# Subtracting the low half of an expert's weights in two short bursts on VectorE, with half of the work on GpSimd

## The chip, the cores and the metric

The kernel runs on one core of a Trainium2 chip. The metric is device microseconds of one execution of the whole program, the median of several. TensorE (PE) multiplies, VectorE (DVE) and ScalarE (ACT) work on tiles in SBUF and PSUM, GpSimd (POOL) issues the gathers and scatters by index and does some arithmetic, SyncE (SP) issues most plain transfers.

## The reference

The program computes a graph attention layer over 3125 nodes and 53125 edges, and then a mixture of eight experts over the nodes. Only the second part is touched by the change:

```python
logits = flat @ router_w.T
probs = softmax(logits); topk_probs, topk_idx = top_k(probs, 2)   # normalised to a sum of 1
h1 = einsum('nc,ehc->neh', flat, w1)
h3 = einsum('nc,ehc->neh', flat, w3)
h = silu(h1) * h3
y = einsum('neh,ech->nec', h, w2)
out = einsum('ne,nec->nc', gates, y)                              # gates: topk_probs at topk_idx
```

There are 256 channels, 682 hidden units and 8 experts; each node goes to 2 of them. All is float32.

## The kernel before, in words

The graph layer and the routing fill the first 630 us or so. Then comes the expert stage: the 6250 pairs of a node and its expert are sorted by expert and padded to 56 slots of 128 rows, about seven slots for each expert in turn. For each slot, GpSimd gathers 128 rows (L884), PE transposes them (L1169) and multiplies them by w1 and w3 of the slot's expert in two column halves (L1445), ScalarE applies silu (L1138, L1151), VectorE multiplies the two (L2041 for the first half, L2047 and L2049 for the second), PE transposes the result (L1479) and multiplies it by w2 (L1491, L1498), VectorE scales it with the gate (L2086, L2089; this is called the gated product here), and GpSimd adds it to the output rows (L877).

PE multiplies float32 numbers as a sum of a high and a low part. So each operand exists twice: the high part is what is left after a copy into the reduced format, and the low part is the number less the high part. For the rows and the hidden tile, ScalarE makes the high part (L1131; L1144 and L1145) and VectorE the low one (L2058; L2069 and L2072). In the product with w2, L1491 takes the high part of the hidden tile and L1498 the low part.

The weights of an expert lie in 4264 columns: w1, w3 and, from column 2728 on, w2. They too are split: ScalarE copies them to the high part in two pieces (L551), and the low part is a subtraction (L560, called the split here) that VectorE does for piece 0 and GpSimd for piece 1. Piece 0 has 2842 columns, piece 1 has 1422. Experts 0 and 1 are split ahead of the loop, expert 0 on VectorE alone and expert 1 on GpSimd alone. Experts 2 to 7 are split inside the loop, each in one slot, some four slots before its first use. Which slot that is depends on the routing, so it stands in a table (split_both), and in every slot from the third on each engine reads the table and branches over the split if the entry is 0.

The order of work on each engine is written out as a list of stages with lags, one turn for each slot:

```python
run(dve, SLOTS, RING, 1, [(2, hidT_low), (1, hid_first), (0, xT_low), (1, hid_second), (2, gated),
                          (0, lo_piece)])
```

So VectorE does, in a turn: the low part of the hidden tile of two slots ago (L2069, L2072), the first half of the hidden product (L2041), the low part of the rows (L2058), the second half (L2047, L2049), the gated product of two slots ago and, if the table says so, its piece of the split. GpSimd does a gather, an add, and its piece. An instruction waits on its own engine for semaphores, and all behind it on that engine waits too. The gated product waits for PE (y_psum) and for the add of two slots earlier (y_added); L1491 of the next slot waits for the gated product (y_ready); L1498 waits for L2072 (hidT_lo_ready). The first use of an expert on PE waits for both of its low pieces (lo_split).

Of the kernel before, what the change touches and what calls it, by code (L numbers as in the profile page):

```python
# [38 lines left out]
RING = 4  # L39
# [31 lines left out]
W1_AT, W3_AT, W2_AT = 0, KC * H, 2 * KC * H  # L71
WE = W2_AT + NH * C
RAW = 3
PIECES = ((0, 2 * WE // 3), (2 * WE // 3, WE))
CHUNKS = [(i * WE // 8, (i + 1) * WE // 8) for i in range(8)]
SLOTS = (2 * N + E * (P - 1)) // P
DUMP = NP
# [28 lines left out]
def build(nc, x, src, src_batch, dst, dst_by_edge, dst_ends, mark_rows, wt, w_func, w_func_t, w_self_t, att_nodes, att_edge,  # L106
          router, experts, out):
    fp32, i32, fp16, fp32r = mybir.dt.float32, mybir.dt.int32, mybir.dt.float16, mybir.dt.float32r
    ALU, ACT, AX = mybir.AluOpType, mybir.ActivationFunctionType, mybir.AxisListType
# [4 lines left out]
    with ExitStack() as ctx:  # L114
        def sb(name, shape, dt=fp32):
            return ctx.enter_context(nc.sbuf_tensor(name, shape, dt))

        def sem(name):
            return ctx.enter_context(nc.semaphore(name))
# [5 lines left out]
        split_w = sb("split_w", [P, 4 * WE], fp32r)  # L125
# [28 lines left out]
        split_both = sb("split_both", [1, SLOTS], i32)  # L154
# [93 lines left out]
        Wf = W[:, :, :].rearrange("p e w -> p (e w)")  # L248
# [167 lines left out]
        hi_split = sem("hi_split")  # L416
        lo_split = [sem(f"lo_split{p}") for p in range(2)]
# [74 lines left out]
        def run(eng, total, ring, peel, stages):  # L492

            def turn(r, k):
                for lag, stage in stages:
                    q, kk = divmod(k - lag, ring)
                    t = r * ring + (k - lag)
                    if isinstance(t, int) and not 0 <= t < total:  # L500
                        continue
                    stage(t, kk, r + q)
            rounds, rest = divmod(total, ring)
            for r in range(peel):
                for k in range(ring):
                    turn(r, k)
            if peel < rounds:
                with eng.Fori(peel, rounds) as r:
                    for k in range(ring):
                        turn(r, k)  # L510
            for k in range(rest + max(lag for lag, _ in stages)):
                turn(rounds + k // ring, k % ring)
# [5 lines left out]
        def held(eng):  # L518


            eng.sem_inc(passed[str(eng.engine)], 1)
# [16 lines left out]
        def old_max(s):  # L538
            return scal[:, bass.ds(s // GROUPS * 3 + 2, 1)]

        def raw(e, piece):
            a, b = PIECES[piece]
            return Wf[:, bass.ds((e % RAW) * WE + a, b - a)]

        def split(e, part, piece):
            a, b = PIECES[piece]
            return split_w[:, bass.ds((e % 2) * (2 * WE) + (part * WE + a), b - a)]

        def split_hi(eng, e):
            for piece in range(2):  # L550
                nc.scalar.activation(split(e, 0, piece), raw(e, piece), ACT.Copy).then_inc(hi_split, 1)  # L551

        def split_lo(eng, v, e, piece):
            eng.wait_ge(hi_split, 2 * e + (1 + piece))
            if not isinstance(e, int):
                eng.wait_ge(lo_split[piece], e)
                held(eng)
            else:
                eng.wait_ge(lo_split[piece], e)
            v.tensor_tensor(split(e, 1, piece), raw(e, piece), split(e, 0, piece).bitcast(fp32), ALU.subtract)\  # L560
                .then_inc(lo_split[piece], 1)
# [12 lines left out]
        def early_route(t):  # L574

            for b, (lo, hi) in enumerate(ROUTES[:-1]):
                i = t - BATCH * (hi - 1)
                if 0 <= i < 9 + CHUNKS_OF[b]:
                    return b, i
            return None, None  # L580

        def split_named(eng, table, t, work):

            e = eng.value_load(table[0:1, bass.ds(t, 1)], min_val=0, max_val=E - 1)
            with eng.If(e > 0):
                work(e)
# [317 lines left out]
        def _(act):  # L904
# [112 lines left out]
            def in_order():  # L1017
# [5 lines left out]
                def route(t, k, r):  # L1023
                    b, i = early_route(t)
                    if i == 1:
                        exp_of(b)
# [480 lines left out]
        def _(dve):  # L1507
            v = nc.vector
# [563 lines left out]
                v.tensor_tensor(low, ps[7][HALF_P:P, P:2 * P], low.bitcast(fp32), ALU.subtract)\  # L2072
                    .then_inc(hidT_lo_ready, 1)

            def lo_piece(t, k, r):
                if isinstance(t, int) and t < 2:
                    return
                split_named(dve, split_both, t, lambda e: split_lo(dve, v, e, 0))

            def gated(t, k, r):  # L2080
                e = dve.value_load(expert_of[0:1, bass.ds(t, 1)], min_val=0, max_val=E - 1)
                dve.wait_ge(y_psum, t + 1)
                if at_least(t, 2):
# [5 lines left out]
                v.scalar_tensor_tensor(y_out[:, k % 2, :], ps[5][:, 0:C], xg_flat[:, bass.ds(e, 1)], y_part[:, :],  # L2089
                                       ALU.mult, ALU.add).then_inc(y_ready, 1)  # L2090

            run(dve, SLOTS, RING, 1, [(2, hidT_low), (1, hid_first), (0, xT_low), (1, hid_second), (2, gated),
                                      (0, lo_piece)])


# [52 lines left out]
```

## Time and profile before

| what | value |
|---|---|
| median of three runs | 1036.96 us (1035.76 to 1038.64) |
| profiled execution | 1035.33 us |
| its span | 1033.5 us |
| busy over the span: PE, DVE, ACT, POOL | 840.7, 630.6, 454.5, 590.7 us |
| granted TensorE clock, mean of the span | 0.918 |

The profile shows one execution. Times are microseconds from the start of the span; durations of single instructions are often given in ns. Idle time stands in brackets behind an instruction, with what ended it; "issue" there means that the engine waited for nothing that the profile shows. A name with q behind the engine (DVEq) is the engine's sequencer: reading a register from memory, adding registers, branching.

### The profile page before, as it was taken

How to read it: one execution, taken by the hardware profiler on the slowest of the kernel's cores; microseconds unless marked ns; L12 is line 12 of the kernel's file. 1: busy time of each engine (PE TensorE's matmuls, PEld its weight loads, DVE VectorE, ACT ScalarE, POOL GpSimd, SP SyncE). 2: the span in 40 equal slices, each digit the busy share in tenths (PEclk: the TensorE clock that was granted, in tenths of full speed). 3: DMA queues.
4: the chain of work that ended last, by engine and by line, in shares of the span. 5: the costliest groups of instructions: out<-in, count | busy, mean ns of one | idle time of the engine just before them, and what ended most of it. 6: DMA issues, size and time to landing. Idle time of an engine off the chain costs nothing.

```text
span 1033.5 us, 19169 instructions
## 1 busy us (share of the span) xinstructions
PE 840.7 (81%) x4512; PEld 701.0 (68%) x4513; DVE 630.6 (61%) x2235; ACT 454.5 (44%) x1066; POOL 590.7 (57%) x554
## 2 busy tenths in 40 slices
PE   7936869855875777777567968999999999999995
PEld 7803445544654566565456856898988989898994
DVE  6444555655665677766577869556566555656553
ACT  4323243464566446545644842343424343343331
POOL 1277777777777777777777002636356353535332
PEclk9967989987888788888878989999999999999998
DMA  7577666555555555555554244544343422222221
GB/s 249 174 247 250 203 190 190 139 175 183 147 136 141 135 150 137 140 147 135 142 150 130 63 141 141 122 91 90 71 102 68 113 36 41 41 39 36 39 41 21
DMA packets 81158, 128.87 MB, mean 125 GB/s; under 512 B 21372, under 2 KB 56705, under 8 KB 80593
## 3 DMA queue, kind: packets, MB, share of 16 engines
q0 software_dynamic: 30720, 69.90, 28.8%
q1 hardware_dynamic: 43161, 51.59, 16.3%
q10 hardware_dynamic: 7200, 6.56, 1.9%
q8 instruction: 23, 0.38, 0.2%
q14 instruction: 54, 0.44, 0.1%
HBM read 106.86 MB, written 17.86 MB: 121 GB/s over the span
## 4 chain that ended last, share of the span: by engine, by line
PE 60%; DVE 14%; DMA 10%; issue 7%; POOL 6%; DVEq 2%; ACT 0%; SPq 0%; POOLq 0%; ACTq 0%
PE bank L1445 20%; PE bank L1382 12%; DMA early<-ztab,early 7%; PE bank L1491 7%; POOL early L837 6%; PE bank L1343 4%; PE bank L1479 3%; PE bank L1498 3%; PE bank L1169 2%; DVE acc L1918 2%; PE bank L1185 2%; PE bank L1251 2%; PE bank L1254 2%; PE bank L1222 1%; DVE early L1861 1%
## 5 line engine op out<-in xcount | busy, mean ns | idle before, releaser
L837 POOL DMA_INDIRECT early<-ztab,early x416 | 397.4, 955 | 167.0 <-issue 125.0
L1445 PE MATMUL bank<-split_w,operands 128*128 x1344 | 247.4, 327 | 2.4 <-issue 1.9
L1382 PE MATMUL bank<-early,W 128*128 128x258 f32 x832 | 228.4, 425 | 6.4 <-DVE W L1895 6.1
L1445 PEld LDWEIGHTS bank<-split_w,operands 128*128 128x128 f32 x1344 | 210.0, 189 | 7.6 <-issue 5.5
L1382 PEld LDWEIGHTS bank<-early,W 128*128 128x128 f32 x832 | 168.2, 212 | 52.7 <-issue 23.9
L884 POOL DMA_INDIRECT xg<-ttab,slot_rows x56 | 58.3, 1040 | 225.6 <-DVE late L2089 153.4
L1058 ACT ACTIVATE W<-early 128x128 f32<-128x128 f32 x208 | 91.0, 484 | 125.3 <-PE bank L1382 122.0
L1343 PE MATMUL bank<-ident,early 128*16 128x128 f32 x104 | 23.6, 372 | 130.3 <-DVE early L1878 130.1
L877 POOL DMA_INDIRECT out_rows<-late,slot_rows x56 | 103.1, 1841 | 36.1 <-issue 15.4
L1343 PEld LDWEIGHTS bank<-ident,early 128*16 128x16 f32 x104 | 10.2, 118 | 141.8 <-DVE early L1878 138.7
L1138 ACT ACTIVATE late<-bank 128x384 f32<-128x384 f32 x56 | 27.3, 488 | 178.9 <-PE bank L1445 173.5
L1491 PE MATMUL bank<-split_w,operands 128*128 x336 | 96.8, 396 | 2.9 <-ACT operands L1145 2.8
L2069 DVE TENSOR_TENSOR operands<-bank,operands 128x512 fp32r<-128x512 f32 x112 | 49.7, 486 | 69.8 <-ACT operands L1144 69.8
L1047 ACT ACTIVATE early<-iota_row,W 128x128 f32<-128x128 f32 x208 | 70.6, 388 | 0.0
L2086 DVE TENSOR_SCALAR late<-bank,xg 128x256 f32<-128x256 f32 x56 | 27.1, 485 | 70.1 <-PE bank L1491 35.7
L1849 DVE TENSOR_TENSOR early<-edge_sb,early 128x4 f32<-128x4 f32 x104 | 16.6, 159 | 86.3 <-DMA early<-ztab,early 70.8
L1491 PEld LDWEIGHTS bank<-split_w,operands 128*128 128x128 f32 x336 | 60.4, 188 | 11.2 <-issue 3.8
L1222 PE MATMUL bank<-W,xg 128*32 128x512 f32 (+2 forms) x104 | 51.9, 632 | 18.1 <-issue 9.5
L1918 DVE SCALAR_TENSOR_TENSOR acc<-bank,W,acc 128x258 f32 x104 | 45.9, 482 | 30.8 <-issue 18.7
L1895 DVE TENSOR_SCALAR W<-iota_row,W,early 128x128 f32<-128x128 f32 x208 | 63.6, 351 | 0.2 <-issue 0.2
L1843 DVE TENSOR_TENSOR_SCAN W<-W,bank 16x512 f32<-16x512 f32 x26 | 31.4, 1208 | 40.5 <-PE bank L1343 40.5
L1034 ACT ACTIVATE early<-bank 128x32 f32<-128x32 f32 x26 | 5.1, 197 | 109.1 <-PE bank L1356 109.1
(243 smaller groups left out, 1412.4 us busy)
## 6 DMA issues: line engine op xcount, KB each, us to landing
W<-in_wt SPq DMA_DIRECT2D x26, 512.0 KB, 4.8
W<-in_experts SPq DMA_DIRECT2D x40, 266.5 KB
early<-ztab,early POOLq DMA_INDIRECT x416, 2.9
W<-in_experts SPq DMA_DIRECT2D x3, 2132.0 KB
early<-in_x SPq DMA_DIRECT2D x26, 128.0 KB, 2.2
early<-ztab SPq DMA_DIRECT2D x25, 128.0 KB
early<-late SPq DMA_DIRECT2D x25, 128.0 KB
out_rows<-early ACTq DMA_DIRECT2D x25, 128.0 KB, 1.8
```

Source lines behind the costliest of these rows:

```text
L837: nc.gpsimd.indirect_dma_start(out=zg[:, k * KG + c, :], out_offset=None, in_=ztab, in_offset=bass.IndirectOffsetOnAxis(ap=src_here[:, k / ...
L877: nc.gpsimd.indirect_dma_start(out=out, out_offset=bass.IndirectOffsetOnAxis(ap=slot_rows[:, 2 * t + 1:2 * t + 2], axis=0), in_=y_out[:, k ...
L884: nc.gpsimd.indirect_dma_start(out=xg[:, k, :], out_offset=None, in_=ttab, in_offset=bass.IndirectOffsetOnAxis(ap=slot_rows[:, 2 * t:2 * t ...
L1047: last = nc.scalar.activation(dist[:, k % 2, c * P:(c + 1) * P], iota_row[:, :], ACT.Abs, bias=dst_at[:, cols(t * KG + c, 1)], scale=-1.0)
L1058: last = nc.scalar.activation(prob_hot[:, k % 3, c * P:(c + 1) * P], dist[:, k % 2, c * P:(c + 1) * P], ACT.Relu, bias=prob[:, at:at + 1], ...
L1222: last = mm(ps[1][0:end - first, 0:G], att_pad[:, GROUPS - 2 - g:GROUPS - 2 - g + end - first], vec_in[:, n % W_RING, m * G:(m + 1) * G], ...
L1343: last = mm(ps[0][0:BC, i * P:(i + 1) * P], e_ring[:, at + lo:at + lo + BC], order[:, :], start=True, stop=True)
L1382: last = mm(ps[2 + k // 2 % 2][:, 0:ZR], prob_hot[:, k % 3, c * P:(c + 1) * P], zg[:, k * KG + c, :], start=(k % 2 == 0 and c == 0), stop= ...
L1445: last = mm(bank[:, 0:n], x[:, (k % 2 * KC + c) * P:(k % 2 * KC + c + 1) * P], split_w[:, bass.ds(at + (part + w + c * H), n)], start=(i = ...
L1491: return mm(ps[5][:, 0:2 * C].rearrange("p (b c) -> p b c", c=C), hidT_hi[:, i * P:(i + 1) * P], split_pairs[:, bass.ds(two, 2), W2_AT + i ...
L1895: last = v.tensor_scalar(prob_hot[:, k % 3, c * P:(c + 1) * P], iota_row[:, :], dst_at[:, cols(t * KG + c, 1)], prob[:, at:at + 1], ALU.is ...
L1918: v.scalar_tensor_tensor(acc[:, bass.ds(to, ZR)], ps[2 + k // 2 % 2][:, 0:ZR], of[:, cols(t - 1, 1)], acc[:, bass.ds(to, ZR)], ALU.mult, A ...
```

## The change

The weights of experts 1 to 7 are cut into two equal pieces of 2132 columns. GpSimd's piece 1 in the loop has 2132 columns. VectorE's piece 0 is done in two bursts of 1066 columns: the first ahead of the gated product, the second behind it. Each burst reads the table and branches for itself; the first waits for the high part (hi_split), and the second reports the piece as done (lo_split). Expert 0 is cut where w2 begins, at column 2728, in place of 2842.

```diff
--- before.py
+++ after.py
@@ -71,7 +71,9 @@
 W1_AT, W3_AT, W2_AT = 0, KC * H, 2 * KC * H
 WE = W2_AT + NH * C
 RAW = 3
-PIECES = ((0, 2 * WE // 3), (2 * WE // 3, WE))
+BURSTS = ((0, WE // 4), (WE // 4, WE // 2))
+FIRST_PIECES = ((0, W2_AT), (W2_AT, WE))
+PIECES = ((0, WE // 2), (WE // 2, WE))
 CHUNKS = [(i * WE // 8, (i + 1) * WE // 8) for i in range(8)]
 SLOTS = (2 * N + E * (P - 1)) // P
 DUMP = NP
@@ -538,12 +540,16 @@
         def old_max(s):
             return scal[:, bass.ds(s // GROUPS * 3 + 2, 1)]
 
+        def piece_of(e, piece):
+
+            return FIRST_PIECES[piece] if isinstance(e, int) and e == 0 else PIECES[piece]
+
         def raw(e, piece):
-            a, b = PIECES[piece]
+            a, b = piece_of(e, piece)
             return Wf[:, bass.ds((e % RAW) * WE + a, b - a)]
 
         def split(e, part, piece):
-            a, b = PIECES[piece]
+            a, b = piece_of(e, piece)
             return split_w[:, bass.ds((e % 2) * (2 * WE) + (part * WE + a), b - a)]
 
         def split_hi(eng, e):
@@ -578,6 +584,12 @@
                 if 0 <= i < 9 + CHUNKS_OF[b]:
                     return b, i
             return None, None
+
+        def split_lo_part(v, e, part):
+            a, b = BURSTS[part]
+            low = split_w[:, bass.ds((e % 2) * (2 * WE) + (WE + a), b - a)]
+            high = split_w[:, bass.ds((e % 2) * (2 * WE) + a, b - a)]
+            return v.tensor_tensor(low, Wf[:, bass.ds((e % RAW) * WE + a, b - a)], high.bitcast(fp32), ALU.subtract)
 
         def split_named(eng, table, t, work):
 
@@ -2072,10 +2084,20 @@
                 v.tensor_tensor(low, ps[7][HALF_P:P, P:2 * P], low.bitcast(fp32), ALU.subtract)\
                     .then_inc(hidT_lo_ready, 1)
 
-            def lo_piece(t, k, r):
+            def lo_burst(t, k, r):
                 if isinstance(t, int) and t < 2:
                     return
-                split_named(dve, split_both, t, lambda e: split_lo(dve, v, e, 0))
+
+                def work(e):
+                    dve.wait_ge(hi_split, 2 * e + 1)
+                    dve.wait_ge(lo_split[0], e)
+                    split_lo_part(v, e, 0)
+                split_named(dve, split_both, t, work)
+
+            def lo_rest(t, k, r):
+                if isinstance(t, int) and t < 2:
+                    return
+                split_named(dve, split_both, t, lambda e: split_lo_part(v, e, 1).then_inc(lo_split[0], 1))
 
             def gated(t, k, r):
                 e = dve.value_load(expert_of[0:1, bass.ds(t, 1)], min_val=0, max_val=E - 1)
@@ -2089,8 +2111,8 @@
                 v.scalar_tensor_tensor(y_out[:, k % 2, :], ps[5][:, 0:C], xg_flat[:, bass.ds(e, 1)], y_part[:, :],
                                        ALU.mult, ALU.add).then_inc(y_ready, 1)
 
-            run(dve, SLOTS, RING, 1, [(2, hidT_low), (1, hid_first), (0, xT_low), (1, hid_second), (2, gated),
-                                      (0, lo_piece)])
+            run(dve, SLOTS, RING, 1, [(2, hidT_low), (1, hid_first), (0, xT_low), (1, hid_second), (0, lo_burst),
+                                      (2, gated), (0, lo_rest)])
 
 
 def kernel(x, src, dst, edge_attr_64, node_vec1, L0_gnn_W_self, L0_gnn_W_func, L0_gnn_W_att,
```

On VectorE, in a turn of the loop before, from the wait ahead of the gated product to the next hidden tile:

```order
L2086 ISA [waits y_added]
L2086 TENSOR_SCALAR late<-bank,xg 128x256
L2089 SCALAR_TENSOR_TENSOR late<-bank,xg,late 128x256 [waits y_half]
L584 ISA
L584 TENSOR_LOAD split_both
L584 ISA x2
L585 COMPARE_AND_BRANCH
L554 ISA
L560 ISA [waits hi_split,lo_split0]
L560 ISA
L560 TENSOR_TENSOR split_w<-W,split_w 128x2842
L585 UNCONDITIONAL_BRANCH
```

The one piece of 2842 columns stands behind both steps of the product. In the changed kernel, whose lines have moved, the same engine and turn, from the last hidden product (L2061, which was L2049) to the read ahead of the gated product:

```order
L2061 TENSOR_TENSOR late<-late,bank 128x298
L596 ISA
L596 TENSOR_LOAD split_both
L596 ISA x2
L597 COMPARE_AND_BRANCH
L2092 ISA
L592 ISA [waits lo_split0,hi_split]
L592 ISA
L592 TENSOR_TENSOR split_w<-W,split_w 128x1066
L597 UNCONDITIONAL_BRANCH
L2103 ISA
L2103 TENSOR_LOAD expert_of
```

A read, a branch and the first burst now stand ahead of the read of expert_of, which belongs to the gated product. Further on in the same turn, the two steps of the product (L2108 and L2111, which were L2086 and L2089) and what follows:

```order
L2108 TENSOR_SCALAR late<-bank,xg 128x256
L2111 SCALAR_TENSOR_TENSOR late<-bank,xg,late 128x256 [waits y_half]
L596 TENSOR_LOAD split_both
L596 ISA x2
L597 COMPARE_AND_BRANCH
L592 ISA x2
L592 REGISTER_ALU
L592 TENSOR_TENSOR split_w<-W,split_w 128x1066
L597 UNCONDITIONAL_BRANCH
L2079 ISA [waits y_psum]
L2081 TENSOR_TENSOR operands<-bank,operands 128x512 [waits hidT_hi_ready]
```

The second burst has the place of the old piece, with no wait of its own ahead of it. The first step of the next hidden tile (L2081, which was L2069) follows it as it followed the old piece.

## Rows read from the trace of the kernel before

**Rows 1.** Stretches: start:end, us, busy us and count by engine, clock, DMA.
```profile
681.84:688.47 6.63, 6.63 (x45) 6.28 (x44) 3.54 (x10) 2.17 (x5) 2.58 (x2) 1.00 0.40 82
...
701.81:709.83 8.02, 7.15 (x46) 6.18 (x45) 6.29 (x15) 2.17 (x5) 7.56 (x4) 1.00 0.31 59
...
sum 48.07, PE 43.00 PEld 37.29 DVE 37.02 ACT 13.01 POOL 45.29; mean PE 7.17 PEld 6.22 DVE 6.17 ACT 2.17 POOL 7.55
```

**Rows 2.** Waits, 640 us to the end: us in total, times, longest.
```profile
PE bank L1498 <- DVE operands L2072: 3.2, 6, 0.6
```

**Rows 3.** Order of time on PE: start, us, instruction, [idle before].
```profile
681.84 1.33 PE L1491 MATMUL bank<-split_w,operands 128*128 x5
683.01 0.74 PE L1498 MATMUL bank<-split_w,operands 128*128 x5
...
683.83 1.21 PE L1445 MATMUL bank<-split_w,operands 128*128 x6
...
703.78 0.86 PE L1498 MATMUL bank<-split_w,operands 128*128 x5 [0.64 <-DVE operands L2072]
...
705.10 1.31 PE L1445 MATMUL bank<-split_w,operands 128*128 x6 [0.23 <-issue]
```

**Rows 4.** Order of time on VectorE: an ordinary product, then the first split.
```profile
690.89 0.48 DVE L2086 TENSOR_SCALAR late<-bank,xg 128x256 f32<-128x256 f32 x1 [1.58 <-PE bank L1491]
...
696.59 0.46 DVE L2049 TENSOR_TENSOR late<-late,bank 128x298 f32<-128x298 f32 x1
697.53 0.49 DVE L2086 TENSOR_SCALAR late<-bank,xg 128x256 f32<-128x256 f32 x1 [0.49 <-PE bank L1491]
698.06 0.48 DVE L2089 SCALAR_TENSOR_TENSOR late<-bank,xg,late 128x256 f32<-128x256 f32 x1
699.50 3.12 DVE L560 TENSOR_TENSOR split_w<-W,split_w  x1 [0.96 <-issue]
702.53 0.89 DVE L2069 TENSOR_TENSOR operands<-bank,operands 128x512 fp32r<-128x512 f32 x2
703.43 0.29 DVE L2072 TENSOR_TENSOR operands<-bank,operands 64x128 fp32r<-64x128 f32 x1
```

**Rows 5.** Groups by form, the split: count, busy us, mean ns, idle before.
```profile
L560 POOL TENSOR_TENSOR split_w<-W,split_w x6 | 22.9, 3819 | 0.0
...
L560 DVE TENSOR_TENSOR split_w<-W,split_w x6 | 18.7, 3121 | 5.6 <-issue 5.6
...
L560 POOL TENSOR_TENSOR split_w<-W,split_w 128x2842 fp32r<-128x2842 f32 x1 | 6.3, 6280 | 6.4 <-DVE slot_done L2024 6.4
...
L560 POOL TENSOR_TENSOR split_w<-W,split_w 128x1422 fp32r<-128x1422 f32 x1 | 3.3, 3256 | 0.0
...
L560 DVE TENSOR_TENSOR split_w<-W,split_w 128x2842 fp32r<-128x2842 f32 x1 | 3.0, 3044 | 0.0
...
L560 DVE TENSOR_TENSOR split_w<-W,split_w 128x1422 fp32r<-128x1422 f32 x1 | 1.6, 1630 | 0.0
```

**Rows 6.** VectorE's sequencer reading registers: ns min/median/max, first and last start.
```profile
L2081 DVEq TENSOR_LOAD <-expert_of x56: 301/566/744, 649.0 to 1020.6; - x56
...
L2081 DVEq TENSOR_LOAD <-expert_of x1: 647/647/647, 695.5 to 695.5; - x1
...
L584 DVEq TENSOR_LOAD <-split_both x1: 303/303/303, 698.1 to 698.1; - x1
```

**Rows 7.** Order of time on GpSimd, in the first split slot.
```profile
698.81 0.99 POOL L884 DMA_INDIRECT xg<-ttab,slot_rows  x1 [3.76 <-DVE late L2089]
700.10 3.98 POOL L877 DMA_INDIRECT out_rows<-late,slot_rows  x1 [0.30 <-issue]
703.54 3.82 POOL L560 TENSOR_TENSOR split_w<-W,split_w  x1
```

**Rows 8.** Chain of waits, the start of the expert stage: start, us, what.
```profile
633.34 6.49 DMA xg<-ttab,slot_rows
```

## The prediction

> **What bounds the kernel now.** I read first the stretches table. In an ordinary slot of the expert stage (one tile of 128 token rows) PE is busy for all of its 6.63 us; the slot in which VectorE splits weights lasts 8.02 us with PE busy 7.15 us, at the same granted clock of 1.00; the six slots of that kind add up to 48.07 us [rows 1]. Against six ordinary ones, 48.07 − 6 × 6.63 = 8.3 us are lost, 1.38 us a slot. That is all the time that this change can reach there.
>
> The waits and the order of time on PE say what ends last. In all six, PE stops at the L1498 matmuls for VectorE's L2072, the last part of the hidden tile's low half [rows 2]. In an ordinary slot L1498 follows the first L1491 by 683.01 − 681.84 = 1.17 us and the next tile's first L1445 by 1.99 us; in the first split slot, which begins at 701.81, they come after 1.97 and 3.29 us [rows 3]. So 0.80 us is lost at L1498 and the rest behind it, where PE idles 0.23 us for nothing but its own sequencer: from the release (L2072 ends at 703.43 + 0.29 = 703.72) to L1445 (705.10) takes 1.38 us.
>
> VectorE's order of time gives the cause. L2049 ends at 697.05, the gated product runs from 697.53 to 698.54, then comes 0.96 us of issue and the split's 3.12 us, and L2069 starts right behind, at 702.53 [rows 4].
>
> **The change part by part.** *The old piece.* From the second step of the product (698.06) to the split's start are 1.44 us, in which the sequencer reads the table and branches; from there to L2069 another 3.03 us [rows 4]. So L2069 = gated start + 0.53 + 1.44 + 3.03 = 697.53 + 5.00.
>
> *The new bursts.* 1422 columns took 1630 ns, 2842 took 3044 ns and in the loop 3121 ns [rows 5]: (3044 − 1630) / 1420 = 1.00 ns a column. The old piece shrinks by 2842 − 1066 = 1776 columns, 1.77 us: 3.03 − 1.77 = 1.26 us for one burst.
>
> *Where burst 1 starts.* Its table read stands behind L2049 on VectorE's sequencer, where today the read of expert_of stands, and that one began at 695.5 [rows 6], 1.5 us before L2049 ended: the sequencer works ahead of the arithmetic. That read took 0.65 us; the one ahead of the split took 0.30 us from 698.1, which leaves 1.1 us to 699.50 for the branch and registers [rows 4, 6]. So burst 1 can start at 695.5 + 0.65 + 1.1 = 697.25, or at 697.05 (the end of L2049) with a short read. I take 697.2.
>
> *What it displaces.* It ends at 697.2 + 1.26 = 698.46; its own branch and the product's reads are worked off meanwhile. The product starts at 698.46 and not 697.53: 0.93 us late. Behind the product wait GpSimd's gather and add and, on PE, the next tile's L1491 at 701.81, which needs y_ready; the product ends near 699.5, 2.3 us ahead of that. What a read of registers does while a burst runs isn't in the trace. The read at 698.1 fell inside L2089 and took 0.30 us, others up to 0.74 us [rows 6]; the lower end is that it hides wholly, the upper that it waits for the burst and the product comes 0.30 + 0.55 = 0.85 us after it. I take the lower, the row nearest to it.
>
> *Burst 2.* The same path behind the product: 0.53 + about 1.40 (there is one register step less than today) + 1.26. L2069 starts at 698.46 + 3.19 = 701.65, where it was 702.53: 0.9 us earlier; with a short read and a short path 1.1 us. I take 1.0 us. For PE L2072 then ends at 702.72, ahead of L1498's due time (701.81 + 1.17 = 702.98), and L1445 starts at 702.72 + 1.38 = 704.10 against 703.80 in an undisturbed slot: 0.3 to 0.4 us of the loss stays, and all of the 1.0 us gets through. Six slots give 6.0 us.
>
> *GpSimd's piece* grows from 1422 to 2132 columns: (6280 − 3256) / 1420 = 2.13 ns a column and 710 columns more make 1.5 us, 1.8 us by the loop's 3819 ns against 3256 [rows 5]: about 5.5 us. Nothing waits for it on PE, as expert e is used four slots later. Behind it in the queue are the next gather and add. Today the gather starts at 698.81 and the add at 700.10, the add is stretched to 3.98 us by the split, and the piece starts at 703.54 [rows 7]. After the change the gather comes near 699.8, the add by 702, the piece from about 703.5 to 709. The next gather, due near 705.5, comes near 709; its rows are used 10 us later. The queue is level again one slot on, so I cost this at nothing; without that cover it would be 1.8 us a slot.
>
> *The added check* stands in every other slot too, about 0.95 us of sequencer ahead of the product, which there idles 1.58 us for PE [rows 4]. With the product's own read (0.3 to 0.74 us) and registers (0.5) it may come 0 to 0.3 us late; the next L2069 waits for ScalarE anyway. Cost nothing.
>
> *The first expert.* 114 columns leave VectorE's first split, which stretched the second gather, and that gather is on the chain of waits for 6.49 us [rows 8]: 114 × 1.00 ns = 0.1 us earlier. Bounds 0 and 0.1; I take 0.1. ScalarE's two copies keep their sum.
>
> Sum: 6.0 + 0.1 = 6.1 us. The profiled execution took 1035.33 us (span 1033.5), which becomes 1029.2; it lay 1.63 us under the median of the runs shown, so the forecast for that median is 1036.96 − 6.1 = 1030.9 us.
>
> **A rule weighed.** GpSimd's gather ran from 698.81 to 699.80 and VectorE's split started inside it at 699.50 without a visible wait, while the add issued during the split took 3.98 us [rows 4, 7]. The Trainium skill, SBUF — State Buffer, section "SBUF: two separate sides", says of the ports that VectorE and GpSimd share that whichever instruction starts first holds them to its end and the other blocks fully, also for a VectorE instruction with two SBUF inputs against a GpSimd instruction that reads SBUF. The add agrees with that rule; the split that started under the gather does not. By the rule the change would come out as rival 1 or, at worst, rival 3.
>
> **The rivals.** *1, a burst waits for the gather, or a read for a burst.* Gather near 699.8 to 700.8, burst 2 due near 700.4: it waits 0.4 us, or the read costs up to 0.85 us. The gain per slot falls to 0.2 to 0.6 us: 1 to 4 us, near 1034. For it: the add and the split did collide. Against: the split of before did not wait. 17%.
> *2, nothing gained.* If burst 1 shows the 0.96 us of issue that the old split shows, it ends at 697.05 + 0.96 + 1.26 = 699.27, and L2069 starts at 699.27 + 3.2 = 702.5, as before: 1037. Against: the read at 695.5 works ahead. The same result comes if the bursts aren't shorter than measured. 12%.
> *3, slower.* GpSimd holds the ports through gather and add, and burst 2 starts only behind the add, at about 699.8 + 1.0 + 0.3 + 1.6 = 702.7 in place of 700.4. L2069 is then 2.3 − 1.0 = 1.3 us later than before in six slots: 7.8 us, 1044.8. It decides once burst 2 waits over 1.0 us. Against: the split under the gather. 7%.
> The forecast keeps 64%; its own range is 1029.5 to 1032.3 (gain 4.7 to 7.5).
>
> **How the numbers follow.** About 0.3%, 3.1 us, can be told from no change. Faster by more: the forecast's 64% and two thirds of rival 1, 76%. Within: the other third (5%) and rival 2, 17%. Slower: 7%. The range starts where all 8.3 us go, 1036.96 − 8.4 = 1028.6, less a little for the runs, and goes up into rival 1 to a gain of 1.9 us: 1028.4 to 1035.0.
>
> **What will show it.** In the six split slots: bursts of 1.3 us, the first right behind the hidden tile's last product, with under 0.3 us of idle time, the second about 1.4 us behind the product's second step; PE's L1498 with no wait for VectorE; slots of about 7.0 us and a sum near 42; GpSimd pieces of about 5.5 us and no PE wait for gathered rows. I am wrong if burst 1 shows an idle gap of about 1 us, if a burst or a read stretches under GpSimd's work, or if ordinary slots grow beyond 6.65 us.

## The result and the profile after

The changed kernel takes 1028.18 us, the median of six runs (1026.83 to 1029.04), against 1036.34 us for six runs of the kernel before beside it: a ratio of 0.9918 [0.9903, 0.9932], 8.2 us faster. The forecast was 1030.9 us, with a range from 1028.4 to 1035.0; the time lies 0.2 us below that range. The direction and the mechanism held; the size did not.

The profiled execution took 1026.83 us (span 1025.0, granted clock 0.914), 8.50 us less than the one of before. In the text, the loop is the time from PE's first product with w2 in the expert stage (the first tile's L1491, now L1503) to the start of the same product of the last tile but one (the 55th of 56); it went from 368.08 to 360.23 us. So 7.85 of the 8.50 us come from there.

Stretches of the changed kernel, the first and the third of the six slots with a split, and the sum of the six (columns as in [rows 1]):

```profile
701.34:708.08 6.74, 6.74 (x45) 6.30 (x44) 5.00 (x14) 2.17 (x5) 6.58 (x3) 1.00 0.18 22
...
788.38:795.24 6.86, 6.86 (x45) 6.29 (x44) 4.68 (x13) 2.17 (x5) 6.55 (x3) 1.00 0.23 26
...
sum 40.23, PE 40.23 PEld 37.86 DVE 29.06 ACT 13.03 POOL 39.13; mean PE 6.71 PEld 6.31 DVE 4.84 ACT 2.17 POOL 6.52
```

The sum falls from 48.07 [rows 1] to 40.23 us, and PE is now busy for all of it. Six ordinary slots would take 39.8, so 0.45 us are left of a loss of 8.3. All of the loop's gain is here: without its six split slots the loop takes 320.0 us in both kernels.

All waits of PE in the changed kernel from 640 us on (us in total, times, longest):

```profile
PE bank L1503 <- ACT operands L1157: 2.2, 2, 1.1
PE bank L1457 <- DVE operands L2070: 0.9, 1, 0.9
```

The wait of [rows 2], six times for the last part of the hidden tile, is gone, and no wait for gathered rows has come in its place.

VectorE in order of time, around the first split slot (the gated product is L2108 and L2111, the hidden tile's low half L2081 and L2084), and behind it PE:

```profile
696.10 0.46 DVE L2061 TENSOR_TENSOR late<-late,bank 128x298 f32<-128x298 f32 x1
696.71 1.27 DVE L592 TENSOR_TENSOR split_w<-W,split_w  x1 [0.16 <-issue]
697.90 0.48 DVE L2108 TENSOR_SCALAR late<-bank,xg 128x256 f32<-128x256 f32 x1
698.41 0.48 DVE L2111 SCALAR_TENSOR_TENSOR late<-bank,xg,late 128x256 f32<-128x256 f32 x1
699.57 1.27 DVE L592 TENSOR_TENSOR split_w<-W,split_w  x1 [0.68 <-issue]
700.76 0.88 DVE L2081 TENSOR_TENSOR operands<-bank,operands 128x512 fp32r<-128x512 f32 x2
701.65 0.29 DVE L2084 TENSOR_TENSOR operands<-bank,operands 64x128 fp32r<-64x128 f32 x1
```

```profile
701.34 1.34 PE L1503 MATMUL bank<-split_w,operands 128*128 x5
702.52 0.75 PE L1510 MATMUL bank<-split_w,operands 128*128 x5
...
703.34 1.31 PE L1457 MATMUL bank<-split_w,operands 128*128 x6
```

Against [rows 4], the path from the end of L2061 (before L2049) to the hidden tile is 700.76 − 696.56 = 4.20 us, where it was 5.48. L2084 ends at 701.94, 0.58 us ahead of L1510, which comes 1.18 us behind the first L1503, its undisturbed distance; before, L1498 stood 0.64 us idle for it [rows 3].

The two reads of VectorE's sequencer (ns min/median/max, first and last start), the groups of the split by form, and GpSimd in order of time:

```profile
L596 DVEq TENSOR_LOAD <-split_both x1: 641/641/641, 695.1 to 695.1; - x1
...
L2103 DVEq TENSOR_LOAD <-expert_of x1: 315/315/315, 696.8 to 696.8; - x1
```

```profile
L566 POOL TENSOR_TENSOR split_w<-W,split_w x6 | 32.2, 5367 | 0.0
...
L592 DVE TENSOR_TENSOR split_w<-W,split_w x12 | 15.2, 1269 | 4.7 <-issue 4.5
```

```profile
699.16 0.99 POOL L896 DMA_INDIRECT xg<-ttab,slot_rows  x1 [4.56 <-DVE late L2111]
700.46 1.85 POOL L889 DMA_INDIRECT out_rows<-late,slot_rows  x1 [0.30 <-issue]
701.76 5.36 POOL L566 TENSOR_TENSOR split_w<-W,split_w  x1
707.28 1.00 POOL L896 DMA_INDIRECT xg<-ttab,slot_rows  x1 [0.16 <-issue]
```

The table is read 1.0 us before L2061 starts, so burst 1 comes 0.15 us behind L2061. The read for the product falls inside burst 1 and takes 0.32 us: a burst doesn't hold a read up. GpSimd's add, issued beside burst 2, takes 1.85 us and not the 3.98 of [rows 7], as burst 2 ends sooner than the old piece did: the add ends 1.47 us behind the end of burst 2 (702.31 and 700.84) and ended 1.46 behind that of the old piece (704.08 and 702.62).

### The profile page after: what moved, and what is told of

It is laid out like the page before. It is cut to its first block, busy times and chain, and to the rows that moved or that the text cites. A ratio compares the mean times of both kernels' runs of the same rounds, so it can differ in the third digit from the quotient of the medians.

```text
span 1025.0 us, 19409 instructions
## 1 busy us (share of the span) xinstructions
PE 843.5 (82%) x4512; PEld 705.4 (69%) x4513; DVE 628.1 (61%) x2241; ACT 454.8 (44%) x1066; POOL 587.0 (57%) x554
## 4 chain that ended last, share of the span: by engine, by line
PE 63%; DVE 10%; DMA 10%; POOL 6%; issue 6%; DVEq 2%; ACT 1%; SPq 0%; POOLq 0%; ACTq 0%
PE bank L1457 20%; PE bank L1394 14%; PE bank L1503 8%; DMA early<-ztab,early 7%; POOL early L849 6%; PE bank L1355 3%; PE bank L1491 3%; PE bank L1510 3%; PE bank L1181 2%; PE bank L1197 2%; PE bank L1263 2%; PE bank L1266 2%; DVE acc L1930 2%; PE bank L1234 1%; DVE early L1873 1%
## 5 line engine op out<-in xcount | busy, mean ns | idle before, releaser
L1394 PE MATMUL bank<-early,W 128*128 128x258 f32 x832 | 231.6, 430 | 6.4 <-DVE W L1907 6.0
L1394 PEld LDWEIGHTS bank<-early,W 128*128 128x128 f32 x832 | 170.6, 215 | 54.6 <-issue 24.8
L889 POOL DMA_INDIRECT out_rows<-late,slot_rows x56 | 90.4, 1614 | 37.3 <-DVE late L2111 16.5
L1503 PE MATMUL bank<-split_w,operands 128*128 x336 | 96.9, 396 | 2.4 <-ACT operands L1157 2.2
L2081 DVE TENSOR_TENSOR operands<-bank,operands 128x512 fp32r<-128x512 f32 x112 | 49.7, 486 | 64.4 <-ACT operands L1156 64.4
L2108 DVE TENSOR_SCALAR late<-bank,xg 128x256 f32<-128x256 f32 x56 | 27.1, 484 | 71.8 <-PE bank L1503 36.9
L1503 PEld LDWEIGHTS bank<-split_w,operands 128*128 128x128 f32 x336 | 60.3, 188 | 10.9 <-issue 3.3
```

Of the source, the lines that this page charges most:

```text
L889: nc.gpsimd.indirect_dma_start(out=out, out_offset=bass.IndirectOffsetOnAxis(ap=slot_rows[:, 2 * t + 1:2 * t + 2], axis=0), in_=y_out[:, k ...
L1394: last = mm(ps[2 + k // 2 % 2][:, 0:ZR], prob_hot[:, k % 3, c * P:(c + 1) * P], zg[:, k * KG + c, :], start=(k % 2 == 0 and c == 0), stop= ...
L1503: return mm(ps[5][:, 0:2 * C].rearrange("p (b c) -> p b c", c=C), hidT_hi[:, i * P:(i + 1) * P], split_pairs[:, bass.ds(two, 2), W2_AT + i ...
```

## The experiments

"Six slots" is the sum of the six split slots, and loop as above, both from the profiled execution; the ratio, with its 95% interval, compares all runs with those of the kernel before beside them, and differs in the fourth digit from a quotient of the medians. The times of single runs are not compared.

| kernel | time, us (runs) | ratio | six slots | loop |
|---|---|---|---|---|
| before | 1036.34 (6) | | 48.07 | 368.08 |
| changed | 1028.18 (6) | 0.9918 [0.9903, 0.9932] | 40.23 | 360.23 |
| changed, again | 1027.90 (6) | 0.9920 [0.9903, 0.9936] | 40.16 | 360.24 |
| equal shares alone | 1031.43 (5) | 0.9949 [0.9930, 0.9968] | 43.64 | 363.61 |
| two bursts alone | 1032.02 (4) | 0.9946 [0.9927, 0.9965] | 44.10 | 364.28 |
| one burst ahead | 1027.71 (4) | 0.9915 [0.9891, 0.9938] | 39.81 | 360.33 |
| two waits ahead of burst 2 | 1027.84 (1) | | 40.56 | 360.79 |
| expert 0's cut alone | 1040.16 (1) | | 48.14 | 368.03 |
| before, again | 1039.61 (1) | | 48.08 | 367.99 |
| GpSimd alone | 1039.34 (10) | 1.0020 [1.0007, 1.0034] | 39.83 | 372.74 |
| GpSimd three quarters | 1029.42 (1) | | 39.84 | 360.47 |
| GpSimd's piece first | 1046.87 (4) | 1.0092 [1.0059, 1.0124] | 54.97 | 377.06 |
| copy in halves | 1027.08 (6) | 0.9908 [0.9891, 0.9926] | 40.58 | 359.33 |
| one burst ahead, copy in halves | 1027.03 (6) | 0.9915 [0.9898, 0.9933] | 39.86 | 358.55 |

**Equal shares alone.** The shares of the changed kernel, with VectorE's 2132 columns in one piece behind the product, as the old one was (lo_piece is the old stage again, here and below):

```diff
-            run(dve, SLOTS, RING, 1, [(2, hidT_low), (1, hid_first), (0, xT_low), (1, hid_second), (0, lo_burst),
-                                      (2, gated), (0, lo_rest)])
+            run(dve, SLOTS, RING, 1, [(2, hidT_low), (1, hid_first), (0, xT_low), (1, hid_second), (2, gated),
+                                      (0, lo_piece)])
```

> The equal shares alone: one piece of 2132 columns on VectorE, behind the product as before; GpSimd has 2132. Theory (only VectorE's path from the end of the hidden product to the next hidden tile counts, and all of what it saves reaches PE): the piece lasts 2.34 us where 2842 columns lasted 3.12, the path from product to L2069's counterpart is 0.7 to 0.8 us shorter, PE's wait of 0.64 us nearly goes, the six split slots sum up to 43.5 us (48.07 before, 40.23 in the changed kernel): 4.5 us faster than before. Rival (GpSimd's collision with the split was the cost, and any shorter piece ends it): a sum near 40.3, 8 us faster.

**Two bursts alone.** The shares of before (VectorE 2842 columns, GpSimd 1422), with VectorE's in two bursts of 1421 columns around the product:

```diff
-BURSTS = ((0, WE // 4), (WE // 4, WE // 2))
+BURSTS = ((0, WE // 3), (WE // 3, 2 * WE // 3))
-PIECES = ((0, WE // 2), (WE // 2, WE))
+PIECES = ((0, 2 * WE // 3), (2 * WE // 3, WE))
```

> The two bursts alone: VectorE keeps 2842 columns, in bursts of 1421 ahead of and behind the product; GpSimd keeps 1422. Theory (path): 0.16 + 1.54 + 0.51 + 1.16 + 1.54 = 4.91 us from the last hidden product to the next hidden tile, against 5.49 before and 4.21 in the changed kernel; the six slots sum up to 44.5 us, 3.5 us faster than before. Rival (order alone does it, as the idle time ahead of the product is filled): a sum near 40.3.

The sum rows of the first and of the second:

```profile
sum 43.64, PE 41.82 PEld 37.30 DVE 32.57 ACT 13.02 POOL 42.48; mean PE 6.97 PEld 6.22 DVE 5.43 ACT 2.17 POOL 7.08
```

```profile
sum 44.10, PE 42.20 PEld 37.32 DVE 33.08 ACT 13.01 POOL 41.32; mean PE 7.03 PEld 6.22 DVE 5.51 ACT 2.17 POOL 6.89
```

Both sums are near what the path theory gave (43.5 and 44.5), and both rivals, with sums near 40.3, fell. Each part alone takes about half of the loss: 4.4 us of it for the shares and 4.0 for the bursts, and together 7.8, nearly their sum. Set beside the mean length of VectorE's path (end of the last hidden product to the next hidden tile), the slots lie on one line: 5.44 us of path give a slot of 8.01, 4.81 (two bursts) one of 7.35, 4.71 (equal shares) one of 7.27, 4.12 (changed) one of 6.71, and 3.27 (one burst ahead, below) 6.64. Down to about 4.1 us each 0.1 us of path is 0.1 us of slot, and below that PE's own work bounds. This is the mechanism that the prediction used. The line holds only while the path starts at the same place: with ScalarE's copy in halves (below) the last hidden product ends 5.82 us ahead of the first split slot and not 4.78, and there a path of 5.02 us gives a slot of only 6.76.

The bursts also give the price of a column in the loop: those of 1421 columns took 1638 ns, and [rows 5] has 3121 ns for the old piece of 2842: 1483 ns for 1421 columns, 1.04 ns each, where the two splits ahead of the loop gave 1.00.

**Two waits ahead of burst 2.** The prediction's path of 1.40 us from the product's second step to burst 2 had come out at 1.16. The old piece had two waits ahead of it; here burst 2 has them again:

```diff
+                    dve.wait_ge(hi_split, 2 * e + 1)
+                    dve.wait_ge(lo_split[0], e)
+                    split_lo_part(v, e, 1).then_inc(lo_split[0], 1)
-                split_named(dve, split_both, t, lambda e: split_lo_part(v, e, 1).then_inc(lo_split[0], 1))
```

> The changed kernel with the two waits of the first burst put ahead of the second burst too (they are long met), which adds register work between the product and the second burst. Theory (the second burst's path was 1.16 us and not the 1.40 of the forecast since those steps are gone): the path grows to 1.3 to 1.4 us, the next hidden tile comes 0.15 to 0.25 us later, and the sum of the six slots rises from 40.23 to 41.0 to 41.6. Rival (PE has room there): the path grows, the sum stays within 0.1 of 40.23.

VectorE in order of time in the first split slot:

```profile
698.65 0.48 DVE L2116 SCALAR_TENSOR_TENSOR late<-bank,xg,late 128x256 f32<-128x256 f32 x1
699.99 1.27 DVE L592 TENSOR_TENSOR split_w<-W,split_w  x1 [0.85 <-issue]
```

The idle time rises from 0.68 to 0.85 us, and this step of the path from 1.16 to 1.34; in the five other slots it grows by 0.17 to 0.18 us too. So two waits that never block cost 0.17 us of sequencer. That is most of the 0.24 by which the prediction missed this step; the other 0.07 has not been tracked down. The six slots, 40.56, lie between theory and rival, because the whole path grew by only 0.06 us in the mean (4.12 to 4.18): burst 1 began 0.19 to 0.35 us earlier behind the last product in the first, fourth and sixth slots. That start differs by 0.19 us in the fourth slot between the two traces of the changed kernel as well. The third slot, whose path grew by 0.30 us, grew by 0.35 (6.86 to 7.21); the others moved by −0.10 to 0.08.

**One burst ahead.** All 2132 columns ahead of the product and nothing behind it, so also one check of the table fewer in every slot:

```diff
-            run(dve, SLOTS, RING, 1, [(2, hidT_low), (1, hid_first), (0, xT_low), (1, hid_second), (0, lo_burst),
-                                      (2, gated), (0, lo_rest)])
+            run(dve, SLOTS, RING, 1, [(2, hidT_low), (1, hid_first), (0, xT_low), (1, hid_second), (0, lo_piece),
+                                      (2, gated)])
```

> Equal shares, but VectorE does its 2132 columns in one piece ahead of the product, so that one read and branch less stand in the path. Theory (path): the product starts 1.9 us later than before, at about the time of the next tile's L1491 less 1.3 us, and the next hidden tile comes 1.6 us earlier than before; the six slots sum up to 39.9 us, 8 us faster than before, as fast as the changed kernel within 0.5 us. Rival (the product is needed early, by PE's next L1491 through y_ready or by GpSimd): PE waits for the product in the six slots, the sum is 42 or more.

The sum of its six slots:

```profile
sum 39.81, PE 39.81 PEld 37.74 DVE 23.97 ACT 13.01 POOL 38.73; mean PE 6.63 PEld 6.29 DVE 3.99 ACT 2.17 POOL 6.45
```

The six slots take 39.81 us, which is all of the loss: the hidden tile starts 0.40 us behind the product's second step, where in the changed kernel burst 2 starts 1.16 us behind it and the hidden tile another 1.19. The time equals the changed kernel's (1027.71 and 1028.18, within their spread), since the slots just ahead of the first and the fourth split slot grow from 6.66 and 6.63 to 6.90 and 6.92 us, which takes the 0.4 us back; why they grow was not looked into. The second burst isn't what makes the change work.

**Expert 0's cut alone**, on the kernel before, beside the kernel before:

```diff
+FIRST_PIECES = ((0, W2_AT), (W2_AT, WE))
+            return FIRST_PIECES[piece] if isinstance(e, int) and e == 0 else PIECES[piece]
-            a, b = PIECES[piece]
+            a, b = piece_of(e, piece)
```

> The kernel before with one edit: expert 0 is cut at column 2728 in place of 2842; experts 1 to 7 as before. In the trace of the kernel before, 16.43 us lie between the first gather of the expert stage and the first L1491; in the changed kernel and the four variants run so far, all with the new cut, 15.48 to 15.57. Theory (the shorter first split lets the second gather land early enough for PE): 15.5 us here, with no PE wait for the second gather; the loop as before, 368.1 us from the first to the last first-L1491. Rival (the 16.43 was one slow landing and nothing of the cut): 16.4 is not bound to the cut, and the copy of the kernel before shows 15.6 or anything between.

> The kernel before once more, for a second trace. Theory: 16.4 us between the first gather and the first L1491, PE waits about 0.8 us for the second gather. Rival (chance): 15.6 us, no wait. The six split slots sum up to 48.0 to 48.2 us under both.

The second gather on GpSimd, first with the cut and then without:

```profile
639.21 3.06 POOL L888 DMA_INDIRECT xg<-ttab,slot_rows  x1 [0.31 <-issue]
```

```profile
638.81 3.19 POOL L884 DMA_INDIRECT xg<-ttab,slot_rows  x1 [0.31 <-issue]
```

The gather is 0.13 us shorter, as forecast, but from the first gather to the first L1491 it takes 15.51 us with the cut and 15.46 without: nothing arrives on PE. In the first trace of before it was 16.43 us, 1 us more than in this one of the same kernel: there PE waited 0.80 us for the second gather's rows, here not at all. As the same kernel shows both, this is no part of the change.

**GpSimd alone.** GpSimd does both pieces, 4264 columns, and VectorE none:

```diff
+                    for piece in range(2):
+                        split_lo(pool, nc.gpsimd, e, piece)
-            run(dve, SLOTS, RING, 1, [(2, hidT_low), (1, hid_first), (0, xT_low), (1, hid_second), (0, lo_burst),
-                                      (2, gated), (0, lo_rest)])
+            run(dve, SLOTS, RING, 1, [(2, hidT_low), (1, hid_first), (0, xT_low), (1, hid_second), (2, gated)])
```

> GpSimd subtracts all 4264 columns of experts 2 to 7, VectorE none; no check stands on VectorE. Theory (VectorE's path alone counts and GpSimd's time is hidden): the GpSimd pieces take 9.5 to 10.7 us together, its gathers and adds come up to 7 us late, and nothing waits for them; the six slots sum up to 39.8 us, 8 us faster than before. Rival (GpSimd's queue is near its limit): VectorE's product waits for the adds or PE for gathered rows in the slots behind, and the gain falls below 5 us.

PE's wait (total, times, longest), GpSimd behind the first split, and PE there:

```profile
PE bank L1185 <- DMA xg<-ttab,slot_rows: 8.8, 6, 1.8
```

```profile
701.64 10.10 POOL L566 TENSOR_TENSOR split_w<-W,split_w  x2
711.89 1.00 POOL L896 DMA_INDIRECT xg<-ttab,slot_rows  x1 [0.16 <-issue]
```

```profile
715.59 0.44 PE L1185 MATMUL bank<-ident,xg 128*128 128x128 f32 x2 [1.69 <-DMA xg<-ttab,slot_rows]
```

The six slots are as short as can be (39.83), but of those behind them five take 8.0 to 8.7 us and one 10.0, as the next gather stands behind 10.1 us of arithmetic. In the one of 10.0, the fourth, PE's wait was 1.84 us, and the granted clock then fell from 1.00 (2.4 GHz) to 0.50 (1.2 GHz) in the stretch from 856 to 858 us. So GpSimd's time is not free without end. PE was due to use the rows at 715.59 − 1.69 = 713.90, 2.0 us after the gather's start; it had them 3.7 us after it.

**GpSimd three quarters.** To find that end: 1066 columns on VectorE, in one burst ahead of the product, and 3198 on GpSimd.

```diff
-PIECES = ((0, WE // 2), (WE // 2, WE))
+PIECES = ((0, WE // 4), (WE // 4, WE))
-            run(dve, SLOTS, RING, 1, [(2, hidT_low), (1, hid_first), (0, xT_low), (1, hid_second), (0, lo_burst),
-                                      (2, gated), (0, lo_rest)])
+            run(dve, SLOTS, RING, 1, [(2, hidT_low), (1, hid_first), (0, xT_low), (1, hid_second), (0, lo_piece),
+                                      (2, gated)])
```

> VectorE does 1066 columns in one burst ahead of the product and GpSimd 3198. With all 4264 columns GpSimd's piece took 10.1 us and PE waited up to 1.8 us for gathered rows. Theory, that GpSimd's queue has 2 to 3 us of room behind a piece of 5.4 us: a piece of 7.5 to 8.0 us still fits, no PE wait for gathered rows over 0.5 us in total, six split slots 39.8 us, loop within 0.6 us of the changed kernel's. Rival, that the room is smaller: PE waits 0.3 to 1 us for rows in each of the six slots behind, the loop 2 to 6 us longer.

```profile
703.50 7.64 POOL L566 TENSOR_TENSOR split_w<-W,split_w  x1
711.30 1.00 POOL L896 DMA_INDIRECT xg<-ttab,slot_rows  x1 [0.16 <-issue]
```

These rows, of GpSimd in order of time, show that a piece of 7.64 us still fits: PE has no wait for gathered rows in the loop, and the loop is 360.47 us. In the changed kernel there is more room: its gather behind the piece starts at 707.28 and PE takes the rows at 712.85, 5.57 us later. If they need 3.7 us, as with GpSimd alone, an estimate of 1.9 us is left there. That is less than the pieces' lengths suggest, since with fewer columns on VectorE GpSimd's piece also begins earlier: 0.34 us ahead of the slot's first L1503 with three quarters (703.50 and 703.84), 0.42 behind it in the changed kernel (701.76 and 701.34).

**GpSimd's piece first.** The split moved ahead of the slot's gather and add on GpSimd, so that it begins before VectorE's first burst does:

```diff
-            run(pool, SLOTS, RING, SLOTS // RING, [(0, gather_rows), (4, add), (0, second_expert), (2, lo_piece)])
+            run(pool, SLOTS, RING, SLOTS // RING, [(2, lo_piece), (0, gather_rows), (4, add), (0, second_expert)])
```

> The changed kernel with GpSimd's piece put ahead of its gather and add of the turn, so that it begins before VectorE's first burst and runs under both bursts. Theory from the old trace (a split starts under a GpSimd instruction without waiting): the bursts keep 1.27 us and start where they did, the six slots sum up to 40 to 41 us, the time is within 0.2% of the changed kernel. Rival (what starts first holds the shared ports to its end): the first burst begins only when the GpSimd piece of 5.4 us ends, some 3 to 5 us late, the six slots sum up to 55 us or more, and the gain is gone.

GpSimd, then VectorE, in order of time around the first split slot, and PE's wait:

```profile
695.72 5.36 POOL L566 TENSOR_TENSOR split_w<-W,split_w  x1
703.40 0.99 POOL L896 DMA_INDIRECT xg<-ttab,slot_rows  x1 [2.32 <-DVE late L2111]
```

```profile
698.33 3.88 DVE L592 TENSOR_TENSOR split_w<-W,split_w  x1
702.13 0.47 DVE L2108 TENSOR_SCALAR late<-bank,xg 128x256 f32<-128x256 f32 x1
...
703.80 1.27 DVE L592 TENSOR_TENSOR split_w<-W,split_w  x1 [0.68 <-issue]
```

```profile
PE bank L1510 <- DVE operands L2084: 8.0, 6, 1.3
```

My theory fell. GpSimd's piece ends at 701.08, and burst 1, begun at 698.33, ends at 702.21, 1.13 us later (1.13 to 1.14 in all six slots): it did nearly all of its work behind GpSimd's. The trace shows that not as idle time but as a burst of 3.88 us. GpSimd's own 5.36 us are those of the changed kernel, so the one that began first lost nothing. That is what the Trainium skill says in SBUF — State Buffer, section "SBUF: two separate sides": whichever of the two starts first holds the shared ports to its end, and the other stands still; here the trace agrees, with 3.88 us for a burst of 1.27. Burst 2 began at 703.80 inside a gather (703.40 to 704.39) and took its 1.27 us: a gather that is under way held nothing. The changed kernel is safe from this only through its order: both bursts begin (696.71, 699.57) before GpSimd's piece does (701.76).

**Copy in halves**, on the changed kernel and on "one burst ahead", beside the changed kernel again. ScalarE's second half of the copy moves behind its second silu, to shorten the slots ahead of the split ones:

```diff
-                    split_hi(act, e)
+                    nc.scalar.activation(split(e, 0, 0), raw(e, 0), ACT.Copy).then_inc(hi_split, 1)
+            def hi_rest(t, k, r):
...
+                            lambda e: nc.scalar.activation(split(e, 0, 1), raw(e, 1), ACT.Copy).then_inc(hi_split, 1))
...
-            run(act, SLOTS, RING, 1, [(0, hi_parts), (1, silu_first), (2, hidT_copy), (0, xT_copy), (1, silu_second)])
+            run(act, SLOTS, RING, 1, [(0, hi_parts), (1, silu_first), (2, hidT_copy), (0, xT_copy), (1, silu_second),
+                                      (0, hi_rest)])
```

> The changed kernel again, to stand beside the kernels with ScalarE's copy in halves on the same chip: six split slots 40.2 us, loop 360.0 to 360.8 us, time about 1028 us by both theories.

> The changed kernel with the second half of ScalarE's copy of the weights moved behind the slot's second silu. The six slots of that copy take 6.86 to 6.94 us in the changed kernel against 6.63. Theory, that what is left of the loss is ScalarE's one long copy ahead of its first silu: these slots fall to 6.63 to 6.70, 0.2 us each, and the loop is 1.2 to 1.5 us shorter than in the changed kernel (about 359 us), the time about 1026.7. Rival, that the second half collides with the copies of the next slot, or the loss comes from elsewhere: the loop stays within 0.4 us of the changed kernel's or grows.

> VectorE's 2132 columns in one burst ahead of the product, and ScalarE's copy in halves as in the kernel beside it. Theory: both add up, six split slots 39.8 us and the loop about 358.6 to 359.0 us, time 1026.3 to 1026.8, the shortest of all. Rival: the single burst makes the product late in slots that now lie closer, the six slots stay over 40.2 and the time equals that of the kernel with the halves alone.

Of the six slots over 6.85 us in the changed kernel, five fall to 6.62 to 6.65 with the halves, as expected. The sixth is the third split slot, which is not ScalarE's loss: it grows from 6.86 to 7.02. So with the two bursts the loop gains only 0.9 us, as the split slots lengthen (40.16 to 40.58); with one burst ahead it gains 1.7 (358.55, the shortest of all). VectorE with the halves and two bursts in order of time, its read of the table, and its idle time ahead of bursts (us in total, times, longest):

```profile
694.47 0.89 DVE L2088 TENSOR_TENSOR operands<-bank,operands 128x512 fp32r<-128x512 f32 x2 [1.31 <-ACT operands L1162]
...
696.76 0.46 DVE L2068 TENSOR_TENSOR late<-late,bank 128x298 f32<-128x298 f32 x1
698.40 1.27 DVE L592 TENSOR_TENSOR split_w<-W,split_w  x1 [1.18 <-issue]
```

```profile
L596 DVEq TENSOR_LOAD <-split_both x1: 630/630/630, 696.8 to 696.8; - x1
```

```profile
DVE split_w L592 <- issue: 9.9, 12, 1.2
```

The same two views of the changed kernel:

```profile
693.96 0.89 DVE L2081 TENSOR_TENSOR operands<-bank,operands 128x512 fp32r<-128x512 f32 x2 [2.50 <-ACT operands L1156]
```

```profile
DVE split_w L592 <- issue: 4.5, 8, 0.7
```

This is the mechanism of rival 2, in another kernel. The burst comes 1.6 us behind its read in both (695.1 to 696.71; 696.8 to 698.40). In the changed kernel the read comes 1.0 us ahead of L2061. There VectorE starts its hidden tile after 2.50 us of waiting for ScalarE, behind the long copy, and what it waits for later in the turn is there already; so, as I read it, the sequencer runs ahead. With the copy in halves the wait is 1.31 us, the read comes only when the last hidden product starts, and all 12 bursts show idle time in place of 8. No run takes that reason by itself, so it is argued and not shown. As to the time, 1027.08 and 1027.03 against 1027.90 beside them can't be told apart: their runs spread from 1025.4 to 1030.2. The 1.7 us are seen in the loop alone.

## Why the prediction fell short

*The bound and its mechanism* held: [rows 1 to 3] named the loss and its place, it is gone there, and path and slot went down one for one, as L1445's fixed 1.38 us behind L2072 says.

*The size of the path* is the step that failed, from the working 0.88 us a slot, taken as 1.0, where 1.28 came in the first slot and 1.31 in the mean. By its terms in the first slot, forecast and measured: burst 1 behind the last product 0.15 and 0.15; burst 1 to the product 1.26 and 1.19; the two steps of the product 0.53 and 0.51; from there to burst 2 1.40 and 1.16; burst 2 to the hidden tile 1.26 and 1.19. That sums to 4.60 and 4.20.
- The 1.40 was the old path less one register step. I saw that burst 2 has no waits of its own, and did not price their absence: 0.17 us by the run with the waits put back.
- The two bursts were taken from the old piece less 1776 columns at 1.00 ns. The loop's price is 1.04 ns, so a burst is 1.27 us long and, overlapping what follows, holds VectorE for 1.19. The prediction had the 3121 ns of the loop beside the 3044, no second length in the loop, and used the slope of the two splits ahead of the loop.

So "0.3 to 0.4 us stays" failed with it: 0.45 us in all six slots stayed. Six times 1.31 is 7.84 us, 1.8 more than forecast.

*The base.* 1036.96 was the median of three runs; six have 1036.34. Those 0.6 us, the 1.8 and 0.3 us of rest make up the 2.7 between forecast and result. The low end of the range was set where all the loss goes, from the higher median; nearly all of it did go.

*Burst 1's start* (697.2 − 697.05 = 0.15 us behind the last product) and the reads hidden under a burst held. In part that is luck: over the six slots burst 1 starts between 0.09 us ahead of the end of the last product's record and 0.31 behind it. The run with the copy in halves shows on what the first rests: on a slot ahead in which VectorE is late.

*GpSimd's piece* measured 5.37 us against "about 5.5", and cost nothing. The reason given was wrong: the next gather's rows aren't used 10 us later but 5.57, and a piece twice as long makes PE wait. The cover is about 1.9 us, and the prediction had no row for it.

*The first expert's cut* was to give 0.1 us and gave nothing that can be seen. *The added check* cost nothing outside of the six slots, where the loop takes 320.0 us as before.

*The rivals.* Neither the read that waits for a burst nor the burst that waits for a gather (1) showed: burst 2 began at 699.57, inside the gather of 699.16. Nothing gained (2) did not come here. Ports held (3) did not come either, but what I argued against it, that the split of before began under a gather, says nothing about GpSimd's arithmetic: its piece began after both bursts, and when it began first the kernel was slower than before by 0.9%.

## What to carry to other kernels

Price a moved instruction by the path ahead of it, waits that never block included, and by the slope of its own kind in the same stage; then see whether the sum takes the slot near its floor, and if it does, set the low end of the range from that floor and the lowest base that the runs allow. Where VectorE and GpSimd both subtracted in this kernel, VectorE stood still when GpSimd had begun first, and the trace showed the standing as a long instruction and not as idle time. A share moved to an idle engine is free only up to the due time of what is queued behind it, and that due time has to be read from a row.

## What the runs showed of the hardware that was not expected

- A VectorE subtraction of 1.27 us was recorded with 3.88 us when it began under GpSimd's subtraction, and GpSimd's was no longer than otherwise; under a gather in flight it took 1.27 us.
- In the first split slot of four kernels GpSimd's add was issued while VectorE's subtraction ran. It ended 1.46 to 1.47 us behind the end of that subtraction each time: 3.98 us (before), 3.24 (equal shares), 2.21 (two bursts) and 1.85 (changed), against 1.59 us for an add beside none.
- Two waits that are already met cost 0.17 us on VectorE's sequencer.
- A register read inside a burst took 0.32 us, within the 0.30 to 0.74 us of reads without one [rows 6].
- With GpSimd's piece first, PE idled 1.34 us at L1510 in the sixth split slot, and the granted clock went from 1.00 (2.4 GHz) to 0.50 (1.2 GHz) in the stretch from 948 to 950 us; that slot took 10.44 us against 8.83 to 9.13 for the five others, whose waits were about as long (1.32 to 1.34 us) and whose clock stayed at 1.00. With GpSimd alone the same fall came behind the longest of six waits (1.84 us) and not behind the five of 1.14 to 1.69. What set these two slots apart stays open.
